# The sorting of a graph's edges, moved from a stage of its own into the stage that makes the attention's inputs

**Profile.** The page is one execution under the profiler, slowest core; times in us unless marked ns, Lnnn a source line. Parts: engine busy times, 40 slices in busy tenths (PEclk is TensorE's granted clock), DMA queues, the critical chain, the costliest instruction groups (busy, mean ns, idle before and its releaser), DMA issues. The chain is left out here.

```text
span 3477.5 us, 58471 instructions
## 1 busy us (share of the span) xinstructions
PE 2898.7 (83%) x17260; PEld 2421.3 (70%) x17260; DVE 2129.3 (61%) x3875; ACT 1752.8 (50%) x3559; POOL 1463.5 (42%) x1535
## 2 busy tenths in 40 slices
PE   0799992346677999999999879967977986999998
PEld 0799991224456999999999756645755665888886
DVE  7466666888654666656665325723752575777777
ACT  0565650013153444444444446745754664777777
POOL 1677507773281222222222373374357232333333
PEclk9999995568698999999999999999999997999999
DMA  0555534441663333333333233442443343444443
GB/s 6 163 154 157 154 122 136 126 128 50 219 183 117 121 120 118 121 121 118 119 116 113 87 105 100 140 116 86 134 135 103 104 140 125 148 151 151 149 149 139
DMA packets 246428, 438.67 MB, mean 126 GB/s; under 512 B 36748, under 2 KB 165558, under 8 KB 246278
## 3 DMA queue, kind: packets, MB, share of 16 engines
q1 hardware_dynamic: 154518, 284.34, 25.6%
q10 hardware_dynamic: 61840, 87.75, 6.9%
q0 software_dynamic: 29920, 64.64, 6.9%
HBM read 279.34 MB, written 157.06 MB: 125 GB/s over the span
## 5 line engine op out<-in xcount | busy, mean ns | idle before, releaser
L1297 POOL TENSOR_TENSOR mid_x_buf<-mid_x_buf,mid_bd_b 128x256 f32<-128x256 f32 x320 | 237.6, 778 | 665.8 <-ACT mid_xn L1414 665.8
L2036 POOL TENSOR_TENSOR post_x1o<-post_x1b,post_bb_b 128x1024 f32<-128x1024 f32 x80 | 192.3, 2404 | 379.3 <-DMA post_x1b<-x1b_rows 379.3
L1639 PE MATMUL sum_bank<-sum_h_src,sum_sel_l 128*128 x1056 | 266.1, 397 | 94.3 <-SPq L1608 61.7
L1619 POOL DMA_INDIRECT sum_h_src<-h_rows,packed x294 | 283.0, 963 | 89.5 <-issue 84.1
L1856 POOL TENSOR_TENSOR layer_z<-layer_z,weights_nb_b 128x256 f32<-128x256 f32 x240 | 171.8, 748 | 339.5 <-DVE layer_z L1900 339.5
L1639 PEld LDWEIGHTS sum_bank<-sum_h_src,sum_sel_l 128*128 128x128 f32 x1056 | 193.0, 193 | 168.7 <-issue 146.6
L1668 DVE TENSOR_TENSOR sum_sel_l<-iota_row,pointers 128x512 f32<-128x512 f32 x132 | 90.9, 692 | 287.6 <-PE sum_bank L1639 276.5
L1529 DVE TENSOR_TENSOR mid_hidT_lo<-mid_hid,mid_hidT_hi 128x256 fp32r<-128x256 f32 x160 | 93.7, 585 | 241.3 <-ACT mid_hidT_hi L1429 241.3
L1766 PE MATMUL layer_a_ps<-layer_zT,weights_wa 128*128 128x512 f32 x480 | 217.4, 596 | 1.3 <-DVE layer_aT_lo L1870 1.3
L577 DVE TENSOR_TENSOR pre_xT_lo<-pre_xT_ps,pre_xT_hi 128x1024 fp32r<-128x1024 f32 x80 | 98.0, 1225 | 163.5 <-ACT pre_xT_hi L512 163.5
L1255 PE MATMUL mid_w_ps<-mid_xnT_hi,inputs_w_hi 128*128 128x256 f32 x1280 | 181.8, 284 | 1.3 <-DVE mid_xnT_lo L1493 1.0
(11 more groups left out here) (279 smaller groups left out, 8000.9 us busy)
## 6 DMA issues: line engine op xcount, KB each, us to landing
x1b_rows<-mid_x_buf ACTq DMA_DIRECT2D x80, 512.0 KB, 3.4
post_x1b<-x1b_rows SPq DMA_DIRECT2D x80, 512.0 KB, 3.4
pre_x_buf<-in_x_dram SPq DMA_DIRECT2D x79, 512.0 KB, 3.8
mid_x_buf<-in_x_dram SPq DMA_DIRECT2D x79, 512.0 KB, 4.4
out_dram<-post_x1o SPq DMA_DIRECT2D x78, 512.0 KB, 2.6
layer_h_row<-h_rows SPq DMA_DIRECT2D x60, 512.0 KB, 4.4
h_rows<-rows SPq DMA_DIRECT2D x60, 512.0 KB
scores_prow<-pair_pointers SPq DMA_DIRECT2D x44, 256.0 KB, 3.3
```

Source lines behind the costliest of these rows:

```text
L1297: ins = nc.gpsimd.tensor_tensor(x_buf[:, s, n:n + HID], x_buf[:, s, n:n + HID], bd2_b[:, n:n + HID], ALU.add)
L1619: pool.indirect_dma_start(out=h_src[:, i, :], out_offset=None, in_=h_dram, in_offset=bass.IndirectOffsetOnAxis(ap=env.packed[:, i, 0:1], a ...
L1639: nc.tensor.matmul(bank[:, bass.ds(tile & (BANKS - 1), 1), 0:HID], sel[:, k // QUAD % R, u, :], h_src[:, bass.ds(item, 1), :], start=False ...
L2036: nc.gpsimd.tensor_tensor(x1o[:, r, :], x1b[:, u % RB, :], bb_b[:], ALU.add).then_inc(x1o_done.sem, 1)
```

**Timings so far.**

| what | value |
|---|---|
| median of 3 runs | 3482.88 us (3482.82 to 3483.78) |
| profiled execution | 3479.24 us, of which the span is 3477.5 us |
| PE | 2898.7 us busy (83% of the span) |
| DVE | 2129.3 us (61%) |
| ACT | 1752.8 us (50%) |
| POOL | 1463.5 us (42%) |

**Reference program.**

```python
ms = jnp.mean(jnp.square(x), axis=-1, keepdims=True)
x = x * jax.lax.rsqrt(ms + EPS) * rms_w
x = x @ W_down                                   # 10000 x 1024 -> 10000 x 256
xl = (x @ Wl).reshape(n, H, D)
xr = (x @ Wr).reshape(n, H, D)
msg = xl[src] + xr[dst]
act = jnp.where(msg > 0, msg, NEG_SLOPE * msg)
e = jnp.einsum('ehd,hd->eh', act, att)
m = jax.ops.segment_max(e, dst, num_segments=n)
p = jnp.exp(e - m[dst])
...
out = jax.ops.segment_sum(alpha[..., None] * xl[src], dst, num_segments=n)
return out.reshape(n, HID) @ W_up
```

**Modification.** The stage `place_edges` is gone. Its tiles, its semaphores and its instructions for SP, POOL, PE and DVE now stand in `attention_inputs`. DVE makes the edges' tiles and the first half of `onehot` ahead of the first `rest_x`; the rest is cut into pieces of 20 tiles (FEW) or a quarter of the 100 columns, and `sort_edges(p, part)` puts them at three points of the steps 0 to 9: behind the first `rest_x`, behind the second one, and behind `rest_y`. For that DVE's first ten steps are written out, and PE's first four. PE sums the counts in step 3 (TAKEN) into a bank that `left_right` uses too, so DVE copies both results out and raises `taken`. The moves stay in SBUF, without a trip to DRAM, and POOL's scatters wait for `placed`, which DVE raises in step 9, and for the blank tables. The zeros for the scan have 20 tiles instead of 79. SP reads `pairs` back after its last load of x. In the diff, code that is moved but the same is left out.

```diff
 PIECES = 3
+FEW = 20
 MAGIC = 12582912.0
...
-def run(eng, total, unroll, skew, step, last=0):
-    for i in range(unroll):
-        step(i, i, 0)
-    with eng.Fori(1, (total - last) // unroll) as q:
+def run(eng, total, unroll, skew, step, last=0, first=0):
+    first = first or unroll
+    for i in range(first):
+        step(i, i % unroll, i // unroll)
+    with eng.Fori(first // unroll, (total - last) // unroll) as q:
...
-        zeros = sb("zeros", [EP, NARROW_TILES, EC], BF16)
+        zeros = sb("zeros", [EP, FEW, EC], BF16)
...
-            sp.dma_start(moves_dram, moves[:]).then_inc(out_done, 16)
...
 @block.sync
+            sp.dma_start(src_i[:], src.rearrange("(p c) -> p c", p=EP)).then_inc(edges_in, 16)
+            sp.dma_start(dst_i[:], dst.rearrange("(p c) -> p c", p=EP)).then_inc(edges_in, 16)
             sp.dma_start(wd_whole[:], W_down.rearrange("(k p) n -> p k n", p=P)).then_inc(weights_in, 16)
...
-                    sp.dma_start(moves[:], moves_dram).then_inc(weights_in, 16)
+                    sp.wait_ge(made, 8)
+                    sp.dma_start(packed_dram.rearrange("(p k) c -> p k c", p=P), no_edge[:]).then_inc(blank_out, 16)
+                    sp.dma_start(pointers_dram.rearrange("(p k) c -> p (k c)", p=P), no_node[:].bitcast(I32)).then_inc(blank_out, 16)
             run(sp, T, 2, 0, step, last=2)
+            sp.wait_ge(placed, 1)
+            for w in range(2):
+                sp.dma_start(item_tiles_dram[w].rearrange("(p c) -> p c", p=P), item_tile_i[:, w, :]).then_inc(out_done, 16)
+            sp.wait_ge(out_done, 32)
+            with nc.allow_non_contiguous_dma("items and tiles of four pairs side by side"):
+                sp.dma_start(env.pairs[:], item_tiles_dram[:, 0:PAIRS].rearrange("w (q u) -> q w u", u=QUAD)).then_inc(out_done, 16)
+            sp.wait_ge(out_done, 48)
...
+                if isinstance(p, int) and t == 2 * TAKEN - 1:
+                    pe.wait_ge(taken, 1)
...
+            def sum_counts():
+                pe.wait_ge(counted, 1)
+                pe.wait_ge(xlr_out.sem, xlr_out.room(2 * TAKEN - 1))
+                nc.tensor.matmul(xlr_ps[1][:, 0:TILES], before[:], count[:], start=True, stop=True)
+                nc.tensor.matmul(xlr_ps[1][:, P:P + TILES], ones[:], count[:], start=True, stop=True).then_inc(summed, 1)
+            pe.wait_ge(made, 14)
...
+                    if j == 1 and isinstance(p, int) and p == TAKEN:
+                        sum_counts()
...
-            run(pe, T, 2, 1, step, last=2)
+            run(pe, T, 2, 1, step, last=2, first=4)
...
-                wait_apart(act, (weights_in, 96), *readers)
+                wait_apart(act, (weights_in, 80), *readers)
...
+            def mark(lo, hi):
+                link(v.tensor_tensor(onehot[:, lo:hi], tile_f[:].unsqueeze(1).broadcast_to(over(lo, hi)),
+                                     tile_no[:, lo:hi].unsqueeze(2).broadcast_to(over(lo, hi)), ALU.is_equal))
+            def count_up(lo, hi):
+                link(v.tensor_tensor_scan(rank[:, lo:hi].rearrange("p t c -> p (t c)"), onehot[:, lo:hi].rearrange("p t c -> p (t c)"),
+                                          zeros[:, 0:hi - lo].rearrange("p t c -> p (t c)"), 0.0, ALU.add, ALU.add))
+            def counts():
+                link(v.memset(last[:], 0.0))
+                for lo in range(0, NARROW_TILES, FEW):
+                    hi = min(lo + FEW, NARROW_TILES)
+                    link(v.tensor_copy(last[:, lo + 1:hi], rank[:, lo:hi - 1, EC - 1]))
+                link(v.memset(count[:, NARROW_TILES:TILES], 0.0))
+                link(v.tensor_tensor(count[:, 0:NARROW_TILES], rank[:, :, EC - 1], last[:, 0:NARROW_TILES], ALU.subtract))
+                v.tensor_copy(ones_t[:, 0:1], ones_t[:, 0:1]).then_inc(counted, 1)
+            def shifts():
+                dve.wait_ge(summed, 1)
+                link(v.tensor_copy(base[:], xlr_ps[1][:, 0:TILES]))
+                link(v.tensor_copy(total[:], xlr_ps[1][:, P:P + TILES]))
+                v.tensor_copy(ones_t[:, 0:1], ones_t[:, 0:1]).then_inc(taken, 1)
+                dve.wait_ge(taken, 1)
...
+            def move_up(lo, hi):
+                link(v.tensor_tensor(rank[:, lo:hi], rank[:, lo:hi], shift[0:EP, lo:hi].unsqueeze(2).broadcast_to(over(lo, hi)), ALU.add))
+            def keep(lo, hi):
+                link(v.tensor_tensor(rank[:, lo:hi], rank[:, lo:hi], onehot[:, lo:hi], ALU.mult))
+            def places(lo, hi):
+                link(v.tensor_reduce(packed[:, lo:hi], rank[:, :, lo:hi].rearrange("p t c -> p c t"), AX.X, ALU.add))
+            def make_moves():
...
+            def sort_edges(p, part):
+                if p == 0 and part == 0:
+                    mark(NARROW_TILES // 2, NARROW_TILES)
+                if p == 0 and part == 2:
+                    count_up(0, FEW)
+                if p == 1 and part == 0:
+                    count_up(FEW, 2 * FEW)
+                if p == 1 and part == 2:
+                    count_up(2 * FEW, 3 * FEW)
+                if p == 2 and part == 0:
+                    count_up(3 * FEW, NARROW_TILES)
+                    counts()
+                if p == TAKEN and part == 1:
+                    shifts()
+                if p == 3 and part == 2:
+                    move_up(0, FEW)
+                if p == 4 and part == 0:
+                    keep(0, FEW)
+                if p == 4 and part == 1:
+                    move_up(FEW, 2 * FEW)
+                if p == 5 and part == 0:
+                    keep(FEW, 2 * FEW)
+                if p == 5 and part == 1:
+                    move_up(2 * FEW, 3 * FEW)
+                if p == 6 and part == 0:
+                    keep(2 * FEW, 3 * FEW)
+                if p == 6 and part == 1:
+                    move_up(3 * FEW, NARROW_TILES)
+                if p == 7 and part == 0:
+                    keep(3 * FEW, NARROW_TILES)
+                if p == 7 and part == 1:
+                    places(0, EC // 4)
+                if p == 8 and part < 2:
+                    places((part + 1) * (EC // 4), (part + 2) * (EC // 4))
+                if p == 9 and part == 0:
+                    places(3 * (EC // 4), EC)
+                if p == 9 and part == 1:
+                    make_moves()
+            tiles_of_edges()
+            mark(0, NARROW_TILES // 2)
             rest_x(0, 0, 0)
             rest_x(0, 0, 1)
-            dve.wait_ge(weights_in, 96)
+            dve.wait_ge(weights_in, 80)
...
+                    if isinstance(p, int):
+                        sort_edges(p, j)
...
                 if inside(p, T):
                     rest_y(p, u)
-            run(dve, T, 2, 2, step, last=2)
+                if isinstance(p, int):
+                    sort_edges(p, 2)
+            run(dve, T, 2, 2, step, last=2, first=10)
...
-            pool.wait_ge(weights_in, 96)
...
+            pool.wait_ge(blank_out, 32)
+            pool.wait_ge(placed, 1)
...
-                place_edges(nc, env, src, dst, packed, pointers, item_tiles, moves)
-                attention_inputs(nc, env, x, L0_gnn_W_down, L0_gnn_Wl, L0_gnn_Wr, L0_gnn_rms_w, L0_gnn_att, xl, xr, packed,
-                                 pointers, moves)
+                attention_inputs(nc, env, x, L0_gnn_W_down, L0_gnn_Wl, L0_gnn_Wr, L0_gnn_rms_w, L0_gnn_att, src, dst, xl, xr,
+                                 packed, pointers, item_tiles)
```

More of the change, by code:

```diff
@@ L246, in place_edges @@
         summed = sem("summed")
+        taken = sem("taken")
         placed = sem("placed")
@@ L249, in place_edges @@
         out_done = sem("out_done")
-        T = NARROW_TILES
-        ctx.callback(stage.clear)
-        block = ctx.enter_context(nc.Block())
-        @block.sync
-        def _(sp):
-            sp.dma_start(src_i[:], src.rearrange("(p c) -> p c", p=EP)).then_inc(edges_in, 16)
-            sp.dma_start(dst_i[:], dst.rearrange("(p c) -> p c", p=EP)).then_inc(edges_in, 16)
-            sp.wait_ge(made, 8)
-            sp.dma_start(packed_dram.rearrange("(p k) c -> p k c", p=P), no_edge[:]).then_inc(blank_out, 16)
-            sp.dma_start(pointers_dram.rearrange("(p k) c -> p (k c)", p=P), no_node[:].bitcast(I32)).then_inc(blank_out, 16)
-            sp.wait_ge(placed, 1)
-            sp.dma_start(moves_dram, moves[:]).then_inc(out_done, 16)
-            for w in range(2):
-                sp.dma_start(item_tiles_dram[w].rearrange("(p c) -> p c", p=P), item_tile_i[:, w, :]).then_inc(out_done, 16)
-            sp.wait_ge(out_done, 48)
-            sp.wait_ge(blank_out, 32)
-            with nc.allow_non_contiguous_dma("items and tiles of four pairs side by side"):
-                sp.dma_start(env.pairs[:], item_tiles_dram[:, 0:PAIRS].rearrange("w (q u) -> q w u", u=QUAD)).then_inc(out_done, 16)
-            sp.wait_ge(out_done, 64)
@@ L597, in self_score, with over, tiles_of_edges @@
                                 negate=True).then_inc(self_done.sem, 1)
+            sort = Chain(stage, dve, "sort_chain", 96)
```

(10 more changed lines are left out.)

179 lines of the change are left out of this document (71 added, 108 removed).

**Effect.** The edit saved 1.8% of the run time.

The changed kernel takes 3421.18 us (median of 4 runs, 3420.03 to 3425.12). The kernel before, beside it, takes 3483.3 us (4 runs, 3482.82 to 3483.78). The ratio is 0.9824, with an interval of [0.9807, 0.9841], so 62.1 us were won. The profiled execution took 3422.1 us with a span of 3420.4.

What follows compares the result with a forecast made beforehand. Sorting, then loads, then a PE-bound stage with POOL's scatters beside it. PE's path to 456.9 and POOL's to 457.7 start the next stage at about 458 instead of 524.4: 66 us off 3482.9 gives 3417, range 3407 to 3430.

Steps and rivals of the forecast that it cites:

- Removed: Sorting's own stage, barrier and DRAM trip ahead of the first weight load: load at 1.65 instead of 87.04, 85.4 us earlier.
- DVE's pieces: Sorting's operations cut up on DVE, priced by elements: 0.16 us fixed and 1.04 ns an element.
- The start of the steps: DVE's first operation on x at 12.6 us, PE's first transposes of step 1 at 23.5.
- The clock restart: PE running at the low rate after waits: 1.9 us a restart, 1 us taken in all, ends 0 and 2.
- R series: Start of each step's second rest of x on DVE, old clock: R3 144.5, R4 151.2, R9 212.4, R10 226.3.
- PE's loss: PE's delay by DVE's pieces up to step 11: 16.9 us, its products starting at 238.5 on the old clock.
- POOL's path: Moves ready at 147, 200 scatters in 309.4 us, 3.3 behind, less 2: next stage's first DMA at 457.7.
- (b): POOL's scatters, now without cover, are slow: one in five gives 3439 us, one in eight 3429; chance 0.11.
- (a): Nothing is hidden, DVE's pieces delay PE one for one: 61 us come back, 3458.5 us; chance 0.05.
- (c): All hides better, PE's waits vanish, scatters run at 1.48: DMA at 446 to 450, 3405 to 3409; chance 0.05.
- (d): Waits put PE at the low clock for good, 9.2 us more a step, up to well over 3600; chance 0.03.
- (e): Something else than DVE's order holds the whole stage: at most 11 us go, 3472 us; chance 0.02.

Runs made afterwards that it cites:

- the filler run: The changed kernel with 32 more matmuls on PE in the wait ahead of step 3's products, results overwritten; one execution took 3416.28 us.
- the run with the early table load: The changed kernel without ACT's wait for the constants, so its table load is issued ahead of the wait for PE; one execution took 3416.54 us.
- the kernel with the tensor declared last: The kernel before with the moves' table in DRAM declared last, so row addresses are as in the changed kernel; 3482.44 us, ratio 0.9995.
- the block: The changed kernel with all of DVE's sorting in steps 0 and 1, nothing between the later steps; 3446.82 us, ratio 0.9892.
- the spread kernel: The changed kernel with moves by quarters, DVE's pieces spread to step 16, early table load and early scan of ten tiles; 3406.94 us, ratio 0.9786.
- the kernel with quarters: The changed kernel with moves made and scattered by quarters of the columns, POOL waiting for one quarter at a time; 3426.98 us, ratio 0.9833.
- the kernel in which POOL helps: Moves by quarters and early table load, with POOL making half the marks and doing the shifts' addition and product; 3426.97 us, ratio 0.9837.

**Why the prediction was right, and where its steps were off.**

The forecast, 3417 us within 3407 to 3430, was 4.2 us below the median measured. Its mechanism held: the sorting is hidden in DVE's free time, PE loses some 18 us by it, and POOL and PE end within 3 us of each other. Its terms in order:

- **Removed.** The stage was to start 85.4 us earlier; the load comes at 1.59, not 1.65. Held.
- **DVE's pieces** by elements: 4.37 and 4.16 for the scans were 4.31 and 4.11; 3.64 for a quarter's reduction was 3.72 to 3.82, 0.5 us too little over four; the moves, 4.37, were 4.41 (144.29 to 148.70). Held.
- **The start of the steps missed by 0.7 us.** It was read off the first `rest_x`, 12.6, which was 14.24. I had not counted ACT's new wait for the constants: its table load, which stood beside the wait for x in the kernel before, is issued behind the wait and lands on the path, 1.28 us at 11.82. Only part of it reached PE, whose transposes of step 1 began at 24.20 where 23.5 was forecast: 0.3 us are x's later landing (PE's first transposes at 9.80 against 94.91 − 85.4 = 9.5), 0.4 the load.
- **The clock restart was mis-sized.** I took 1 us with ends of 0 and 2; the filler run measures 2.35 for the first one alone. The R series shows the place: the wait ahead of step 3 (4.21 where 4.5 was forecast) came as said, R3 was 59.58 against 59.1 (144.5 − 85.4), but R4 was 68.11 against 65.8, and from there on the series kept its 2 to 3 us. I had followed PE's delay and not ACT's part of x behind it, on which DVE waits. Of the three restarts that I had counted at most, two came here, at steps 3 and 9, and in the run with the early table load all three. The one at step 9 was covered, as I had said: from R9 to R10 it was 14.0 us where 13.9 was forecast. PE's 155.21 against 153.1 is the first restart's, which the filler run puts at 2.35.
- **PE's loss**: 16.9 + 1 us forecast; 155.21 − (221.65 − 85.4) = 18.96 measured. PE's path to the next stage's DMA: 456.9 forecast, 458.0 in the changed kernel, 458.23 without POOL's last scatters.
- **POOL's path.** The moves were to be ready at 147, and were at 148.70; the first scatter starts 1.03 us behind that, which the sum did not have. 307.4 us for the 200 was 307.8, and 3.3 behind them 3.33. So 460.9 and not 457.7: 1.7 us of it is the later moves, 1.0 the start behind them, 0.4 the pace. The later moves are the restart again, 2.3 us, of which the sum's 147 instead of 146.4 had covered 0.6. The lower end of 296 could not be reached: it has no place for the pauses of POOL's that the last section shows.
- **Two us for the scatters beside DVE's weight splitting** were taken off 309.4. The size is right. In the kernel before, the scatters at 103.97, 106.03 and 108.37 took 1.76, 2.04 and 1.55 us, and in the other execution with the old stage, that of the kernel with the tensor declared last, the same three took 1.76, 2.03 and 1.56. A line of each:

```profile
103.97 1.76 POOL L633 DMA_INDIRECT packed_slots<-pre_moves_sb  x1 [0.30 <-issue]
```

```profile
106.69 2.03 POOL L633 DMA_INDIRECT pair_pointers<-pre_moves_sb  x1 [0.30 <-issue]
```

  Above 1.18 each that is 1.8 us. In the eleven traces whose scatters come after the weight splitting none took over 1.52. That a cast did it is not shown by itself: a cast and subtractions of DVE lie beside the one of 2.04.
- **The base.** I subtracted from the median, 3482.9. With 524.4 to 525.3 for the DMA before and 460.9 to 462.4 after, 62 to 64 us were won where 66 were forecast: 2 to 4 of the 4.2 us. What is left lies within the spread of the part behind. The page of before gives PE 0, 7, 9, 9, 9 tenths in its first five slices, not 9 in the second; the forecast doesn't use it.
- **The price of rival (b)**: one slow scatter in eight adds 21.5 us to 296 and makes 3426, not 3429.

Rivals: (a), nothing hidden, did not come: PE lost 19.0 us and not 61. Its mechanism is seen at work in the block, which costs 25.6 us more than the change and still hides a part. (b), slow scatters, did not come: 1.54 us each. (c) was reached in size (446 to 450) only by the spread kernel. (d), the low clock for good, did not come: the stretch 66 to 71 is at 1.00 again. (e) fell with the start at 1.59.

**What to carry to other kernels.**

Where work moves beside a stage bound by another engine, follow two times and not one: when the bounding engine ends with the delays it is given, and when the engine that consumes the moved result can start; thin pieces help the first and harm the second, and only a cut of the result into parts serves both, as long as the cut's fixed cost falls in steps with room. Of a wait, price not only the idle time but the slow products behind it, along every engine that they hold up (2.35 us for a wait of 4.2 here, in one pair of executions). And compare the point at which the unchanged part begins before comparing two spans, since the unchanged part varied by 6 us between executions.

**What the runs showed of the hardware that was not expected.**

- Two-input work on POOL held two-input work on DVE for its whole length: 0.42 us became 4.82 and 6.06. Moving work to an idle POOL did not shorten the stage: the DMA came 1.6 us behind that of the kernel with quarters.
- POOL needed about 0.7 us for one tile's marks of 100 elements, 28.34 us for 40 of them, where DVE makes 4,000 in one instruction of 4.31 us. The row, from the timeline of the kernel in which POOL helps:

```profile
5.78 28.34 POOL L688 TENSOR_SCALAR pre_onehot<-pre_tile_f 125x100 f32<-125x100 f32 x40 [0.91 <-DVE pre_tile_f L527]
```

- POOL's scatters held single instructions of DVE. In the kernel with quarters, the ten short instructions of the first quarter's moves, made before any scatter, take 0.18 to 0.20 us each. In each later quarter one or two of them, of 25 elements a row, took 0.38 to 0.58 us, and each of these ended with the scatter beside it. Neighbours in its timeline:

```profile
152.75 1.18 POOL L695 DMA_INDIRECT pair_pointers<-pre_moves  x1 [0.31 <-issue]
153.12 0.19 DVE L574 COPY pre_moves<-pre_src_i 125x25 int32<-125x25 int32 x1
153.34 0.58 DVE L575 COPY pre_moves<-pre_dst_i 125x25 int32<-125x25 int32 x1
```

  153.34 + 0.58 is 153.92, the scatter's end 153.93. The copy ahead of it, beside the same scatter, was not held.
- POOL's scatters don't go at one pace. In every one of the thirteen traces there is a pause ahead of the 40th, 78th, 116th, 154th and 192nd scatter (where it gets so far), of 0.7 to 5.2 us instead of 0.30. In the changed kernel the five sum to 9.3 us, in the run with the early table load to 6.9: that is most of the difference between 307.8 and 305.0 us for the 200. One of them in the changed kernel:

```profile
269.43 1.18 POOL L687 DMA_INDIRECT pair_pointers<-pre_moves  x1 [3.31 <-issue]
```

  What POOL does in them no run shows.
- The length of a wait alone did not tell whether slow products follow. Waits of 3.36 to 4.22 us ahead of a step's products were followed by the low level of the clock in every trace that has one. A wait of 2.05 to 2.19 ahead of step 10 was followed by fast products in four executions, and by slow ones (1.94 and 1.91 us for eight) in the run with the early table load. Behind a wait of 2.06 in the spread kernel (132.76) they ran fast.
